# Local attention layers: the mask addition of one tile is put ahead of the reciprocal of an older tile's row sums on VectorE

**Profile.** One profiled execution on the slowest core, in us unless ns is written; L12 is line 12 of the kernel. 1 busy time (PEld: TensorE's weight loads), 2 busy tenths in 40 slices (PEclk: granted clock), 3 DMA queues, 4 the chain that ended last, 5 costly groups with the idle time before them and its releaser, 6 DMA issues.

```text
span 492.6 us, 10826 instructions; the slowest of 8 cores (487.8 to 492.6 us)
## 1 busy us (share of the span) xinstructions
PE 450.3 (91%) x4064; PEld 283.5 (58%) x4064; DVE 383.4 (78%) x752; ACT 365.3 (74%) x825; POOL 198.4 (40%) x240
## 2 busy tenths in 40 slices
PE   6899999999999999988679999999989888879995
PEld 3353344343443443444347777777767777758995
DVE  7869888889898888218888889899889886676342
ACT  5358887888887876755488999999999986346451
POOL 8400000002111112017989788888887934120000
PEclk9869999999999998999799999999999998897999
DMA  6122224413000000002000011424441000000000
GB/s 151 34 50 51 48 47 133 124 47 140 2 2 1 1 0 3 1 11 54 22 23 23 23 28 28 121 64 114 124 125 30 13 1 1 1 0 1 3 7 5
DMA packets 19028, 20.39 MB, mean 41 GB/s; under 512 B 5204, under 2 KB 14208, under 8 KB 18592
## 3 DMA queue, kind: packets, MB, share of 16 engines
q1 hardware_dynamic: 18544, 19.51, 15.6%
q10 hardware_dynamic: 432, 0.20, 0.2%
HBM read 12.88 MB, written 0.13 MB: 26 GB/s over the span
## 4 chain that ended last, share of the span: by engine, by line
PE 59%; ACT 14%; DVE 14%; issue 8%; POOL 5%; DMA 1%; POOLq 0%
PE psum L323 14%; PE psum L293 13%; ACT b_p L948 8%; DVE a_mx L519 5%; DVE b_p L1079 3%; PE psum L306 3%; PE psum L787 2%; ACT L948 2%; PE psum L777 2%; PE psum L1527 2%; PE psum L880 2%; PE psum L392 2%; PE psum L1538 1%; PE psum L373 1%; PE psum L376 1%
## 5 line engine op out<-in xcount | busy, mean ns | idle before, releaser
L519 DVE TENSOR_REDUCE a_mx<-psum 128x1 f32<-128x1024 f32 x128 | 155.4, 1224 | 25.9 <-PE psum L323 25.7
L424 ACT ACTIVATE a_p<-psum 128x512 f32<-128x512 f32 x256 | 139.3, 598 | 34.8 <-PE psum L306 22.7
L323 PE MATMUL psum<-a_k,a_q 64*128 64x512 f32 x256 | 95.6, 461 | 4.7 <-DVE a_mx L519 4.7
L306 PE MATMUL psum<-a_shifted,a_k 64*128 64x512 f32 x256 | 94.5, 450 | 0.2 <-ACT a_shifted L452 0.2
L293 PE MATMUL psum<-a_p,a_v 128*18 128x256 f32 x1024 | 80.4, 388 | 0.2 <-ACT a_oT L461 0.2
L323 PEld LDWEIGHTS psum<-a_k,a_q 64*128 64x128 f32 x256 | 39.7, 191 | 59.5 <-DVE a_mx L519 39.6
L948 ACT ACTIVATE b_p<-b_p,b_mx,b_ss 128x128 f32<-128x128 f32 x128 | 61.9, 485 | 2.4 <-POOL b_mx L1213 2.2
L572 POOL CAST a_nmax<-a_mx 128x8 fp32r<-128x8 f32 x16 | 3.1, 197 | 145.2 <-DVE a_mx L519 145.2
L1205 POOL TENSOR_TENSOR b_ss<-b_ss,minus_half 128x16 f32<-128x16 f32 x16 | 46.6, 2912 | 1.1 <-DVE b_ss L1039 0.2
L1193 POOL TENSOR_TENSOR b_r<-b_t 128x512 f32<-128x512 f32 x32 | 40.6, 1271 | 5.4 <-DVE b_t L1024 5.4
L306 PEld LDWEIGHTS psum<-a_shifted,a_k 64*128 64x128 f32 x256 | 38.5, 188 | 6.0 <-ACT a_p L424 3.4
(11 more groups left out here) (220 smaller groups left out, 930.8 us busy)
## 6 DMA issues: line engine op xcount, KB each, us to landing
b_va<-b_v SPq DMA_DIRECT2D x30, 128.0 KB, 2.3
b_rot<-in_c_rot SPq DMA_DIRECT2D x2, 1024.0 KB, 8.4
b_kT<-in_fc_w SPq DMA_DIRECT2D x8, 256.0 KB, 3.9
b_wqkv<-in_wqkv SPq DMA_DIRECT2D x2, 768.0 KB
b_rot<-in_c_rope SPq DMA_DIRECT2D x1, 1024.0 KB, 5.7
a_k<-a_hi SPq DMA_DIRECT2D x28, 32.0 KB
a_q<-a_hi SPq DMA_DIRECT2D x28, 32.0 KB
b_wqkv<-in_proj_w SPq DMA_DIRECT2D x3, 256.0 KB, 4.2
```

Of the source, the lines that this page charges most:

```text
L306: mm(out, krows[g][rows, kt * P:(kt + 1) * P], shifted[u % 2][rows, :], start=True, stop=True).then_inc(a_soon, 1)
L323: done = mm(out[i], qrows[g][rows, q0:q0 + P], krows[g][rows, i * BANK:(i + 1) * BANK], start=True, stop=True)
L424: act.activation(probs[t % PROBS][:, :], out, ACTF.Exp, scale=1.0 / float(DH0) ** 0.5).then_inc(a_act, 1)
L519: vec.reduce_max(mx[u % 2][:, qt, hh:hh + 1], psum[:, 2 * (k % 2):2 * (k % 2) + 2, :].rearrange("p a k -> p (a k)"), AXX).then_inc(a_dve, 1)
```

**Starting point.**

| what | before |
|---|---|
| time, median of 3 runs (lowest to highest) | 494.34 us (494.3 to 495.39) |
| profiled execution | 494.37 us |
| its span on the slowest core | 492.6 us |
| spans of the 8 cores | 487.8 to 492.6 us |
| busy TensorE / VectorE / ScalarE / GpSimd | 91% / 78% / 74% / 40% |
| the mask addition (line 1079), busy share of the chain that ended last | 3% |
| start of two successive reciprocals (line 1092) | 335.88 and 347.27 us |
| ScalarE busy in the stretch 285 to 308 us | 22.01 us of 23.00 |
| TensorE busy in the same stretch, granted clock | 22.03 us of 23.00, 1.00 |

**Computes.**

```python
def local_attention(q, k, v):                  # 8 heads of 64
    ...
    sim = jnp.einsum('bhwid,bhwjd->bhwij', bq, bk)
    mask = (i < j) | (i > j + WINDOW) | (j == -1)
    sim = jnp.where(mask, -jnp.finfo(sim.dtype).max, sim)
    attn = jax.nn.softmax(sim, axis=-1)
    out = jnp.einsum('bhwij,bhwjd->bhwid', attn, bv)
...
x = x + o @ wo                                  # first residual
h = shift_token(x)
h = (h - mu) / jnp.sqrt(var + 1e-05) * lg + lb
h = h @ w1 + b1
a, g = jnp.split(h, 2, axis=-1)
h = a * jax.nn.gelu(g, approximate=False)
x = x + h @ w2 + b2
```

**Modification.** In VectorE's list of steps the neighbours `sums` (3 rounds behind) and `masked` (2 rounds behind) change places. Nothing else changes: the same instructions, tiles, buffers and semaphores.

```diff
         DVE_STEPS = (("spread", 5), ("kk", 1), ("n", 5), ("p0", 4), ("clip", 1), ("qq", 0), ("second", 6), ("p1", 4),
-                     ("y_spread", 6), ("q", 0), ("nT", 5), ("k", 0), ("sums", 3), ("masked", 2), ("first", 4),
+                     ("y_spread", 6), ("q", 0), ("nT", 5), ("k", 0), ("masked", 2), ("sums", 3), ("first", 4),
                      ("maxima", 2), ("gated", 5), ("y", 6))
```

**Estimate beforehand.** The prediction took ScalarE as nearly the bound in the local layers, waiting only for TensorE's late projections. About 4 us from the rounds plus a few tenths at the stage's ends: 494.3 less 4.2 is 490.1 us, range 488.4 to 492.6.

**Effect.** About level: a run takes 0.4% less time than it did.

| | before | after |
|---|---|---|
| time, median | 494.3 us (15 runs) | 492.38 us (15 runs) |
| ratio, 95% interval | | 0.996, 0.995 to 0.9971 |
| profiled execution, span of the slowest core | 494.37, 492.6 us | 492.38, 490.6 us |
| spans of the 8 cores, their mean | 487.8 to 492.6, 490.6 us | 485.7 to 490.6, 487.7 us |

The change made the kernel 0.4% faster: about 2.0 us (0.004 of 494.3), 1.4 to 2.5 by the interval. That is the forecast direction, and a little under half the forecast size of 4.2 us; 492.38 lies inside the range of 488.4 to 492.6. Two of the 15 runs after, at 513 and 515 us, had a lower granted clock on the cores of one die and are left out of the ratio.

The account below looks back on a forecast made before the run.

Parts of the forecast that it names:

- The main cause: VectorE, local rounds: mask addition starts in the 0.72 us idle ahead of the reciprocal; TensorE's wait of 0.49 us goes.
- ScalarE's two waits nearly vanish: Local rounds: TensorE's projections come about 0.5 us earlier, so ScalarE's two waits for them, 0.49 us together, nearly go.
- a discount: Local rounds: not all of the 0.49 us is kept, as VectorE has less idle time; 0.35 us a round taken.
- The limit that was named: Local rounds: VectorE's own chain through TensorE and ScalarE should limit the round near 11.05 us.
- The number of rounds: Local layers: 0.35 us a round gained for 11 to 12 rounds, about 4 us.
- A few tenths: Rounds at the stage's ends, where mask and residual are waited for longer: a few tenths of a us more gain.
- strongest way to the other side: Where VectorE had not idled, GpSimd's divisions come 1.17 us late; 0.2 us a round lost, about 497 us; slower 0.04.
- GpSimd absorbs the later division: Local rounds: reciprocal and GpSimd's division about 0.45 us later, which GpSimd's 1.35 us of idle time should absorb.

**Why the prediction was right about the direction and wrong about the size.**

**The main cause, as predicted.** VectorE's mask addition no longer waits for ScalarE's exponentials through the reciprocal that stood ahead of it. Before, VectorE idled 0.72 us there, and TensorE then 0.49 us until the mask was added; after, both waits are gone in the steady rounds, and a steady round fell from 11.37 to 11.09 us. Nine such lengths went from 102.39 to 99.90 us on core 0, 2.5 us, and the eight cores agree. With the swap made only in rounds 0 to 14 the steady rounds are 11.09 us too; with it only in the last three they stay at 11.37. The residual addition behind mask and reciprocal moves forward with them, and no run separates the two, but in eight of the nine steady rounds TensorE's wait ended with the mask, and in one with the residual. The Trainium skill describes this way of working in "Perfetto Trace Analysis", section "Optimization Strategy": find the gaps on the engine that matters and the semaphore each waits for, and make that dependency start sooner. This trace agrees, with 0.28 us a round for a gap of 0.49.

**"ScalarE's two waits nearly vanish": this step failed.** The prediction took about 0.5 us of waits a round off ScalarE and, after a discount, kept 0.35. A round kept 0.28. Of ScalarE's two waits, the one ahead of the v copy, 0.20 us, went whole; the one ahead of the square of the q projection fell only from 0.22 to 0.12 us. The spare copies say the same: with a copy of 0.31 us added to ScalarE in each round, the kernel before did not slow at all (11.37 us), and the changed one slowed by 0.10 (11.19), so ScalarE, counted from start to start, idled 0.5 us a round before and still idles 0.2 after. The rest stays because the square waits for TensorE's q projection, which waits for ScalarE's own copies of the turned x, 0.20 us in each steady round. Making the mask earlier cannot shorten that. With a copy put ahead of the x copies instead, its whole 0.18 to 0.20 us appeared in the round (11.29 us).

**The limit that was named was the wrong chain.** The prediction expected a floor near 11.05 us from VectorE's chain through TensorE and ScalarE, and gave no working for the figure. It was close to 11.09 by luck, for in the changed round VectorE idles 0.92 us waiting for the gelu. The floor is the chain of ScalarE with the q projection as a detour. A better estimate could have been had from the page before: ask of ScalarE's wait not only what ends it now, but what that instruction will wait for next.

**The number of rounds was too high: this step failed too.** The count of 11 to 12 rounds is that of ScalarE's waits, and took in waits of the filling and the late rounds. Nine lengths shortened by the full amount, and 9 x 0.28 = 2.5 us stands against the forecast 0.35 x 11 to 12 = 4 us. The filling rounds ahead of them, from the first mask addition to the first gelu, gave some 0.7 us more: 28.9 us before and 28.2 after on the mean of the eight cores. They differ by over 1 us from core to core, but all three profiled kernels with the old order there have means of 28.9 to 29.0, and the four with the new order, all instructions kept, 28.1 to 28.5. The length from round 14 to 15 did not move (11.51 and 11.49): there VectorE had no idle time ahead of the reciprocal.

**"A few tenths" from the late rounds: not kept.** On core 0 the last three lengths lost 0.25 us, but on the mean of the eight cores they grew by 0.2 (30.96 to 31.14). The length from round 15 to 16 grew from 10.15 to 10.68 us, and the next fell from 10.19 to 9.69: together nothing. The last fell from 10.66 to 10.38 on core 0, and was 10.69 to 11.21 us on the five cores whose granted clock was 0.86 from 400 to 412 us. The growth is the price that the prediction had named as its strongest way to the other side, paid once: VectorE had not been idle there, so the reciprocal came a whole mask addition later, and TensorE waited 0.75 us for GpSimd's division. With the reciprocal left out that length was 10.07 us.

**"GpSimd absorbs the later division": right in the steady rounds.** Leaving out the reciprocal moved the division about 0.6 us forward and left the steady round at 11.09 us.

**From the rounds to the measured time.** From the first mask addition to the last division the mean of the eight cores fell from 174.9 to 171.8 us, by 3.1 us: 2.5 in the nine steady lengths, 0.7 in the filling rounds, and 0.2 the other way in the last three. The timed gain was 2.0 us. In the two profiles the stretch ahead of the first mask addition, whose instructions are the same, was 0.8 us longer after (means 239.1 and 239.9), and the stretch behind the last division, from 74.0 to 78.5 us long from core to core before, was 0.6 us shorter. The mean span so fell by 2.9 us, and that of the slowest core, which is the one timed, by 2.0. So parts that the change does not touch vary by as much as the difference.

**What the times alone do not show.** With the swap made only in the last three rounds the kernel timed 492.86 us, almost that of the full change, though its steady rounds stayed at 11.37 us. Its interval just reaches the time before, and the surplus over its rounds lies in work that the edit does not touch: behind the last division the mean of its eight cores is 74.5 us, against 76.6 before and 76.0 with the full change, at a higher granted clock. With the swap only in rounds 0 to 14 it timed 490.3 us, 2 us under the full change, with the same mean span of the eight cores (487.6 and 487.7 us) and a faster slowest core (488.6 and 490.6). So that the gain is made in the steady and the filling rounds is shown by their lengths, not by these times. Why the clock is granted otherwise from core to core and from kernel to kernel stays open.

**What to carry to other kernels.**

In an engine's fixed order, work whose input is ready should not stand behind a tiny instruction that waits for a slower engine, if a third engine waits for that work; the price is that the tiny instruction's own consumer comes later, and here it was paid only where the engine had not been idle. Count the rounds from the starts of one instruction in the timeline, round by round, not from the number of waits in a table, and on several cores: the last three lengths fell on core 0 and grew on the mean of eight. Before a wait is booked as gain, ask what the waiting instruction depends on next: if it leads back to the same engine, that part stays.

**What was unexpected of the hardware.**

The work behind the local layers takes a different time on each core of one execution, and the granted clock goes with it. The kernel before, cores 0 and 6; the columns are the stretch, its length, the busy time of TensorE, weight loads, VectorE, ScalarE and GpSimd, then TensorE's granted clock as a share of full speed, the DMA share and GB/s:

```profile
412.00:432.00 20.00, 17.85 (x130) 14.86 (x129) 12.57 (x49) 9.47 (x27) 5.70 (x9) 0.86 0.01 1
432.00:450.00 18.00, 15.49 (x96) 13.39 (x95) 11.65 (x49) 8.86 (x22) 3.78 (x7) 0.81 0.00 1
```

```profile
412.00:432.00 20.00, 17.01 (x140) 13.52 (x140) 14.27 (x56) 11.08 (x29) 6.38 (x11) 1.00 0.01 1
432.00:450.00 18.00, 15.38 (x96) 11.52 (x96) 13.01 (x53) 9.88 (x22) 3.11 (x6) 1.00 0.00 1
```

Core 0, at 0.86 and 0.81, ended at 492.3 us and needed 78.3 us from its last division; core 6, at 1.00 in both stretches, ended at 487.8 us and needed 74.0. The time of the kernel is that of the slowest core, so it holds the slowest of eight such stretches.

The same copy of 128x128 held ScalarE for 0.31 us ahead of the v copy and for 0.18 us straight behind the gelu, where it starts while the gelu's last part still runs. The cost of the added instruction depended on its place, so a probe should be measured where it stands. Each switch between exponentials and gelu took 1.28 us here, twice in a steady round of 11.09 us, and the next activation started 1.30 us behind the start of the load. The Trainium skill, "ScalarE: Activation LUTs", section "Rules for kernel authors", budgets about 2.7 us for a switch; in this trace the load of 1.28 us is all that shows, and the measurement decides.
